# Attention: the product with the values in two halves of the array's columns, folded afterwards

**Profiler page.** How to read it: one execution, slowest core, us unless ns; L and a number is a source line. 1 busy time by engine, 2 the same in 40 slices (tenths; PEclk the granted TensorE clock), 3 DMA queues, 4 the chain that set the end, 5 groups by cost and what they waited for, 6 DMA issues and landing times. The chain is left out here.

```text
span 3646.0 us, 46590 instructions
## 1 busy us (share of the span) xinstructions
PE 2813.8 (77%) x17664; PEld 2097.1 (58%) x17664; DVE 2481.1 (68%) x4204; ACT 1642.6 (45%) x2294; POOL 222.8 (6%) x137
## 2 busy tenths in 40 slices
PE   4667667766846978877999799999978576887888
PEld 3456555545634656655666566666646355666666
DVE  3544454445348999999999799999999882323222
ACT  1222212222216757755777577777757461111111
POOL 0000000000010000100010000100101000000000
PEclk8788778878878889978988888888889787998999
DMA  3011101110132212211221212212212123131111
GB/s 109 18 34 52 52 6 46 52 48 7 49 86 39 42 22 42 41 23 22 42 41 24 41 24 42 41 23 42 41 23 41 21 42 88 41 79 45 41 41 44
DMA packets 301621, 151.29 MB, mean 41 GB/s; under 512 B 204643, under 2 KB 293094, under 8 KB 301030
## 3 DMA queue, kind: packets, MB, share of 16 engines
q1 hardware_dynamic: 301286, 147.39, 17.6%
HBM read 101.23 MB, written 46.14 MB: 40 GB/s over the span
## 5 line engine op out<-in xcount | busy, mean ns | idle before, releaser
L1256 PE MATMUL banks_at<-at_k,at_q 128*128 128x512 bf16 (+2 forms) x3126 | 620.0, 335 | 89.7 <-DVE at_minus_top L1693 87.4
L1349 PEld LDWEIGHTS banks_at<-at_v,at_probs_t 128*128 128x128 f32 x4096 | 510.0, 202 | 149.7 <-ACT at_probs_t L1474 95.4
L1349 PE MATMUL banks_at<-at_v,at_probs_t 128*128 128x64 f32 x4096 | 534.2, 287 | 12.1 <-DVE at_out L1702 6.9
L1462 ACT COPY at_routed<-at_routed 128x1024 f32<-128x1024 f32 x325 | 339.6, 1045 | 243.1 <-DVE at_routed L1584 243.1
L1256 PEld LDWEIGHTS banks_at<-at_k,at_q 128*128 128x128 bf16 x3126 | 247.5, 103 | 302.1 <-DVE at_minus_top L1693 117.3
L1584 DVE COPY_PREDICATED at_routed<-at_lifted,at_routed 128x1024 f32<-128x1024 int16 x260 | 342.8, 1318 | 21.5 <-ACT at_routed L1462 14.5
L1326 PE MATMUL banks_at<-at_slants,keep_ident 128*128 128x256 f32 x514 | 280.4, 635 | 91.5 <-DVE at_slants L1594 91.5
L1474 ACT COPY at_probs_t<-banks_at 128x1024 f32<-128x1024 f32 x256 | 257.0, 1004 | 145.9 <-PE banks_at L1337 145.9
L1693 DVE CUSTOM_DVE_ANT_0 at_logits<-banks_at,at_cope 128x1024 f32<-128x1024 f32 x256 | 311.3, 1216 | 2.2
L1467 ACT ACTIVATE at_logits<-at_logits,at_minus_top 128x1024 f32<-128x1024 f32 x256 | 293.6, 1147 | 4.6 <-DVE at_minus_top L1693 0.7
L1337 PE MATMUL banks_at<-keep_ident,at_logits 128*128 128x128 f32 x2048 | 290.8, 289 | 0.0
(11 more groups left out here) (286 smaller groups left out, 4300.2 us busy)
## 6 DMA issues: line engine op xcount, KB each, us to landing
at_k<-scratch_k SPq DMA_DIRECT2D x36, 384.0 KB, 5.1
scratch_q<-l_q SPq DMA_DIRECT2D x16, 768.0 KB, 5.8
scratch_k<-l_k SPq DMA_DIRECT2D x16, 768.0 KB, 5.3
l_w<-in_L_ffn_w SPq DMA_DIRECT2D x16, 704.0 KB, 4.9
at_q<-scratch_q SPq DMA_DIRECT2D x72, 128.0 KB, 3.2
at_q<-scratch_q SPq DMA_DIRECT2D x36, 256.0 KB, 4.0
at_k<-scratch_k SPq DMA_DIRECT2D x36, 256.0 KB, 5.8
at_v<-scratch_v SPq DMA_DIRECT2D x36, 256.0 KB, 6.0
```

The source lines that it names most:

```text
L1256: last = nc.tensor.matmul(out, q[:, slot, tile, query_part, :], keys(key_part), start=(step == 0), stop=(step == len(PRODUCTS) - 1))
L1349: last = nc.tensor.matmul(bank[:, 6, t * DH:(t + 1) * DH], probs_t[:, done % 2, m * P:(m + 1) * P], v[:, slot, m, :], start=(m == 0), stop ...
L1462: nc.scalar.copy(out, lower).then_inc(sig["laid"], 1)
```

**Old kernel.**

| | before |
|---|---|
| median of three runs | 3655.75 us |
| the profiled execution, its own time | 3647.76 us |
| its span | 3646.0 us |
| TensorE matmul busy | 2813.8 us (77%) |
| VectorE busy | 2481.1 us (68%) |
| ScalarE busy | 1642.6 us (45%) |
| granted TensorE clock, mean | 0.858 |

**Task.**

```python
P = jnp.flip(jnp.cumsum(jnp.flip(jax.nn.sigmoid(sim), axis=-1), axis=-1), axis=-1)
P = jnp.minimum(P, T_MAX - 1)
...
sim = jnp.einsum('bid,bjd->bij', q, k) * scale
sim = sim + _cope(q, sim, pos_emb)
attn = jax.nn.softmax(sim, axis=-1)
out = jnp.einsum('bij,bjd->bid', attn, v)     # the product that the change rewrites
```

**Patch.** In `apply` the values (64 columns) become the weights and the turned probabilities (128 columns) move. Key tiles with an even number use array columns 0 to 63 and write partitions 0 to 63 of bank 6, those with an odd number use columns 64 to 127 and write partitions 64 to 127, so bank 6 holds two partial sums of the transposed output. ScalarE copies the bank to `halves_t` (`halves_out`), after the lay of level 5 of the next unit. TensorE then multiplies each tile of it with `fold`, two identity matrices of 64 above each other, which adds the halves and turns them back (`fold_halves`), after `count_low` of the next unit. VectorE's `finish` waits for `folded` in place of `av`.

```diff
--- before.py
+++ after.py
@@ -1091,11 +1091,13 @@
         total = sb("total", [P, 2, UT])
         inv = sb("inv", [P, UT])
         out = sb("out", [P, 2, UT, DH])
+        halves_t = sb("halves_t", [P, UT, P])
+        fold = sb("fold", [P, DH])
         ident = keep["ident"]
         sig = make_signals(
             nc, ctx, "at",
             "dve gate_sim tanhs gate tanhs_ahead gate_ahead scanned low counted flag floors16 lifted laid picked slants encoded filled "
-            "table table_out sim logits exp turned turned_out av out "
+            "table table_out sim logits exp turned turned_out av av_out folded out "
             "more_sim more_tanhs more_gate more_scanned more_low more_counted more_flag")
         pass_range = numbers(sig)
 
@@ -1346,10 +1348,20 @@
                 if t == 0 and n:
                     pe.wait_ge(sig["out"], n)
                 for m in range(TILES):
-                    last = nc.tensor.matmul(bank[:, 6, t * DH:(t + 1) * DH], probs_t[:, done % 2, m * P:(m + 1) * P],
-                                            v[:, slot, m, :], start=(m == 0), stop=(m == TILES - 1))
+                    half = m % 2 * DH
+                    last = nc.tensor.matmul(bank[half:half + DH, 6, t * P:(t + 1) * P], v[:, slot, m, :],
+                                            probs_t[:, done % 2, m * P:(m + 1) * P],
+                                            start=(m < 2), stop=(m >= TILES - 2), tile_position=(0, half))
                 if t == UT - 1:
                     last.then_inc(sig["av"], 1)
+
+            def fold_halves(n):
+
+                pe.wait_ge(sig["av_out"], n + 1)
+                for t in range(UT):
+                    last = nc.tensor.matmul(bank[:, 6, t * DH:(t + 1) * DH], halves_t[:, t, :], fold[:], start=True,
+                                            stop=True)
+                last.then_inc(sig["folded"], 1)
 
 
             pe.wait_ge(slot_loaded[0], LOADED)
@@ -1369,6 +1381,8 @@
                     if n:
                         pe.wait_ge(sig["gate_ahead"], n)
                     count_low(n)
+                    if n:
+                        fold_halves(n - 1)
                     for t in range(UT - 1):
                         attend(n, t + 1, n * UT + t + 1)
                         take_slants(n, t + 1)
@@ -1393,6 +1407,7 @@
                     take_slants(n + 1, 0)
                     apply(n, UT - 1)
                     extra(n + 1, n, n + 1, n + 1)
+                fold_halves(count - 1)
                 end_of_pass(pe, "tensor", i + 1, meet)
 
         @block.scalar
@@ -1473,6 +1488,13 @@
                 act.wait_ge(sig["turned"], done + 1)
                 nc.scalar.copy(probs_t[:, done % 2, :], bank[:, 4:6, :].rearrange("p n c -> p (n c)")).then_inc(
                     sig["turned_out"], 1)
+
+
+            def halves_out(n):
+                act.wait_ge(sig["av"], n + 1)
+                if n:
+                    act.wait_ge(sig["folded"], n)
+                nc.scalar.copy(halves_t[:].rearrange("p t q -> p (t q)"), bank[:, 6, :]).then_inc(sig["av_out"], 1)
 
 
             read_table(0, 0)
@@ -1493,6 +1515,8 @@
                 for n in range(count):
                     m = n + 1
                     lay(m, n, 5)
+                    if n:
+                        halves_out(n - 1)
                     lift_by_scalar(n, 2)
                     lift_by_scalar(n, 1)
                     exponential(n, 0)
@@ -1512,6 +1536,7 @@
                     gate_ahead(n + 2, n)
                     turned(n, 3)
                     extra(n, n + 1)
+                halves_out(count - 1)
                 end_of_pass(act, "scalar", i + 1, meet)
 
         @block.vector
@@ -1697,7 +1722,7 @@
             def finish(i, n):
                 dve.wait_ge(sig["exp"], UT * (n + 1))
                 link(nc.vector.reciprocal(inv[:], total[:, n % 2]))
-                dve.wait_ge(sig["av"], n + 1)
+                dve.wait_ge(sig["folded"], n + 1)
                 dve.wait_ge(stored(n), i * STORED + (n // 2 * 16 + 1))
                 nc.vector.tensor_tensor(out[:, n % 2], bank[:, 6, 0:UT * DH].rearrange("p (t d) -> p t d", t=UT),
                                         spread(inv[:, :, None], P, UT, DH), ALU.mult).then_inc(sig["out"], 1)
@@ -1713,6 +1738,9 @@
             link(nc.vector.tensor_copy(pos[:, 1, :], pos_rest[:]))
             link.tick(nc.vector.tensor_tensor(pos[0:DH, 2, :], pos_rest[0:DH], pos[0:DH, 1, :], ALU.subtract))
             link.tick(nc.vector.tensor_copy(pos[DH:P, 2, :], pos_diff[DH:P]))
+            for half in range(2):
+                rows = slice(half * DH, (half + 1) * DH)
+                link.tick(nc.vector.tensor_copy(fold[rows, :], ident[rows, rows]))
             link.sync()
             nc.vector.drain().then_inc(pos_split, 1)
```

**Estimate beforehand.** VectorE was taken to bound the kernel where the change acts. TensorE's gain hardly counting, 0 to 10 us at unit starts and about a microsecond at each pass end summed to nearly nothing: 3658 us, range 3638 to 3692.

**Outcome.** Change in run time: +0.68%.

The changed kernel takes 3681.31 us (median of 4 runs, 3678.53 to 3683.05) against 3656.97 us of the kernel before: the ratio is 1.0068, with a 95% interval of 1.0051 to 1.0085. The profiled execution has a span of 3681.0 us and a mean granted clock of 0.866.

The account below looks back on a forecast made before the run.

Parts of the forecast that it names:

- the likeliest case: Whole kernel: the effects sum to nearly nothing, giving 3658 us.
- the terms of the sum: Late lifts and attend, 0 to 10 us over about 64 units; copy and fold, about a microsecond at each pass end.
- VectorE bounds the stage: Attention stage: in 500 us VectorE is busy 475.06 us, TensorE 416.68 us and ScalarE 334.62 us.
- a gain of TensorE would hardly count: Attention stage: about 2.8 us saved per unit, fold returning about 1.0; counts only where VectorE waits for TensorE, hardly ever.
- two halves of the array's columns overlap: Product in apply: 75 to 90 ns a pass, 16 passes from 2.0 to about 1.3 us; no overlap, one in twenty.
- ScalarE's copy would take 0.6 us: Unit start, before the lifts: half of a copy taking 0.99 us, say 0.6 us, ending near 2025.8.
- the timetable of the unit's start: Halves ready near 2025.2, copy ends near 2025.8, fold near 2026.9; lifts and attend 0.1 to 0.2 us late.
- The term put at 0 to 10 us: Unit starts: lifts and attend 0.1 to 0.2 us late, mostly absorbed; 0 to 10 us over about 64 units.
- later slack would take up most of it: After a unit's start: later slack absorbs most of the 0.1 to 0.2 us delay of lifts and attend.
- The ends of the two passes of the loop: At the end of each of the two passes, copy and fold add about a microsecond.

**Why the prediction was right in its range and wrong at the start of a unit.**

The main cause of the longer time (3681.31 against 3656.97 us, ratio 1.0068) is that the fold stands on TensorE just ahead of the second tile's logits, at a point of the unit where TensorE often runs at 1.2 GHz. VectorE, which bounds the stage, then waits for those logits: 23.3 us in 25 waits, where it had none. With the fold moved behind the turn of the first tile the kernel takes 3659.16 us; with the fold left out and the copy kept, 3655.86 us; with the fold in its place but the clock kept high by filler matmuls, 3654.34 us. The kernel before, measured beside these three, takes 3655.15 us.

The prediction was 3658 us, between 3638 and 3692. The time lies inside, 23 us above the likeliest case. Within 0.2% had the largest chance (0.42), slower 0.36. That it lies inside is owed to the width of the range: the terms of the sum give 12 us more at most, half of the growth.

- That VectorE bounds the stage, and that a gain of TensorE would hardly count, held. TensorE's busy time fell by 113 us (2813.8 to 2700.6) and nothing of it reached the time.
- That two halves of the array's columns overlap held. A pass of the product was put at 75 to 90 ns and measures 76 ns (312.9 us over 4096), and one product at full clock fell from 1.97 to 1.09 us, a little below the 1.3 forecast. The Trainium skill, "TensorE: Matmul & The Clock Gate", Part 3 on packing small matmuls, gives 2.38 times for three column tiles of 32. This trace agrees that column tiles overlap and has 1.8 times for two of 64, with the operands' roles exchanged as well.
- That ScalarE's copy would take 0.6 us and cost next to nothing ahead of the lifts held: it takes 0.59 us, and the kernel with the copy and no fold is as fast as before (ratio 1.0001, 0.9992 to 1.0011).
- The step that failed is the timetable of the unit's start: the last product of a unit in "about 1.6 us at this clock", a fold that ends 1.1 us after the copy, and so second logits that begin 0.1 to 0.2 us late. The product was given something for the low clock and the fold nothing: it was costed at its full-clock time, about 1.0 us, at a place where the trace of before was already falling to half clock. The product there took 2.60 us in place of the usual 1.97, which said so. In a unit at half clock the product takes 1.98 us and the fold 1.97. In the unit at 2014 us of the trace TensorE begins the second logits 1.5 us after VectorE is done with the first, where it was 0.07 us before; the logits themselves take as long as before at this clock (2.34 and 2.31 us). VectorE waits up to 1.5 us. The term put at 0 to 10 us measured 23 us, the growth of the 56 ordinary ones of the stage's 64 units.
- That later slack would take up most of it failed too. Before, in each of the 38 units at half clock throughout, the second logits were ready 0.4 us before VectorE came for them (2003.14 and 2003.56 in one of them), and that was all the slack; in the two units at full clock it was 1.7 us. No row of the prediction measured that slack.
- The ends of the two passes of the loop were put at about a microsecond each. VectorE's wait for the last division grew from 3.7 to 6.0 us at the first end and from 3.2 to 4.2 us at the second, 3.3 us together.

The change did not bring the low clock in, and made it rarer. Before, 38 of the 56 ordinary units ran the stretch around the first and second logits at half clock throughout and 16 more ran a part of it so, at little cost (27.25 us a unit, against 27.09 in the two at full clock). After, 25 did, at 28.25 us against 27.19. But the faster product also left TensorE idle for longer ahead of the slants (127.6 us in place of 58.1 from 1400 to 2900 us), and in 9 of the 25 units the low stretch lasted about 10 us, longer than any before. These took 28.9 us on average and the other 16 took 27.9. A delay on TensorE that was free at 2.4 GHz (31 units, no wait) was not free at 1.2 GHz.

**What to carry to other kernels.**

When work is put into a wait of an engine that is not the bound, measure the slack of the item behind it in the stretch's worst state: read the granted clock of that stretch, and cost new matmuls at it. If the bounding engine takes its input just in time, place the new work behind that input, where a microsecond of TensorE has a later consumer; moving four matmuls by one turn gave back some 20 of 24 us here. Making a product cheaper on an engine that nobody waited for brought nothing here, and its follow-up work cost time all the same.

**What the runs showed of the hardware.**

- Two matmuls in different halves of the array's columns overlap: 16 passes of 128 moving columns with 64-column weights take 1.09 us at full clock, where 16 passes of 64 moving columns with 128-column weights took 1.97 us. The passes of the two halves start 7 ns apart, a pair every 109 ns, where single passes started every 112 ns.
- The granted clock of single units depends on more than the wait ahead of them. After the change two units with nearly the same wait for the slants, 2.43 and 2.34 us, ran their first logits at 1.00 and 0.50. With the waits for the slants cut from 127.6 to 12.7 us (1400 to 2900 us) all 56 ordinary units ran the stretch around the first and second logits at full clock, against 31; 14 of the 56 had a low stretch later in the unit. The Trainium skill, "TensorE: Matmul & The Clock Gate", "What's actually happening", says that activity releases the throttle; the filled waits agree with that.
- A kernel whose TensorE does a little more can be granted much more clock. With the old product and copy and fold added (busy 2817.0 us) 33 of the 56 units ran that stretch at full clock and the mean clock was 0.885; in the kernel before (2813.8 us) 2 did, at a mean of 0.858. Why so little more work shifts the clock so much was not tried.
